# Node sums of a graph attention layer: first nodes kept apart in groups of 256 edges, in place of a running maximum over groups of 512

**Profile.** One profiled execution on the slowest core, in us unless ns is written; L12 is line 12 of the kernel. 1 busy time (PEld: TensorE's weight loads), 2 busy tenths in 40 slices (PEclk: granted clock), 3 DMA queues, 4 the chain that ended last, 5 costly groups with the idle time before them and its releaser, 6 DMA issues. The chain is left out here.

```text
span 3442.3 us, 58198 instructions
## 1 busy us (share of the span) xinstructions
PE 2580.7 (75%) x12388; PEld 1889.9 (55%) x12388; DVE 2501.0 (73%) x6274; ACT 1362.9 (40%) x4046; POOL 2306.6 (67%) x2236
## 2 busy tenths in 40 slices
PE   3775677787877877777777777787777777769979
PEld 1443555565555655555555555555555555546658
DVE  3666677777777777777777777778778777776634
ACT  1342334344443444444344444344334433336610
POOL 4442777777777777777777777777777777736610
PEclk8997788888889888988888888879889887789979
DMA  7431433333434343333333343334333343422217
GB/s 168 119 86 48 107 99 99 99 104 103 106 98 105 97 104 101 103 102 101 102 102 98 101 105 100 101 102 105 104 96 102 101 105 102 105 60 85 85 47 205
DMA packets 236217, 349.57 MB, mean 102 GB/s; under 512 B 105327, under 2 KB 172065, under 8 KB 235943
## 3 DMA queue, kind: packets, MB, share of 16 engines
q0 software_dynamic: 89088, 254.35, 27.8%
q1 hardware_dynamic: 127766, 71.02, 8.5%
q10 hardware_dynamic: 19214, 22.91, 2.1%
HBM read 298.82 MB, written 49.27 MB: 101 GB/s over the span
## 5 line engine op out<-in xcount | busy, mean ns | idle before, releaser
L748 POOL DMA_INDIRECT ring<-h_tab,recb x1792 | 1900.3, 1060 | 697.6 <-issue 542.3
L820 PE MATMUL pB_P<-ring,oh 128*125 128x273 f32 x3584 | 1001.4, 432 | 6.1 <-DVE ring L1161 5.7
L820 PEld LDWEIGHTS pB_P<-ring,oh 128*125 128x125 f32 x3584 | 719.4, 207 | 174.3 <-DVE ring L1161 7.1
L1161 DVE TENSOR_TENSOR ring<-ring 128x1024 f32<-128x1024 f32 x448 | 548.8, 1227 | 70.2 <-ACT ring L973 66.0
L939 ACT ACTIVATE part<-pB_P 125x273 f32<-125x273 f32 x448 | 177.2, 397 | 761.0 <-PE pB_P L820 760.9
L782 PE MATMUL pB_O<-ident,oh 128*125 128x128 f32 x1792 | 349.9, 341 | 56.5 <-DVE oh L1029 56.4
L813 PE MATMUL pB_T<-ident,asc 128*32 128x128 f32 x448 | 84.8, 323 | 366.8 <-ACT asc L955 366.8
L921 ACT ACTIVATE ohT<-pB_O 125x512 bf16<-125x512 f32 x448 | 257.4, 593 | 199.1 <-PE pB_O L782 196.2
L782 PEld LDWEIGHTS pB_O<-ident,oh 128*125 128x125 f32 x1792 | 285.4, 233 | 69.7 <-issue 53.0
L813 PEld LDWEIGHTS pB_T<-ident,asc 128*32 128x32 f32 x448 | 39.0, 107 | 420.0 <-ACT asc L955 413.4
L1090 DVE TENSOR_TENSOR part<-part,ww 125x264 f32<-125x264 f32 x452 | 193.6, 428 | 59.4 <-ACT ww L1012 59.4
(11 more groups left out here) (301 smaller groups left out, 4420.3 us busy)
## 6 DMA issues: line engine op xcount, KB each, us to landing
ring<-h_tab,recb POOLq DMA_INDIRECT x1792
swT_d<-swT ACTq DMA_DIRECT2D x50, 250.0 KB, 2.2
swT<-swT_d SPq DMA_DIRECT2D x50, 250.0 KB, 2.8
penb<-pen SPq DMA_DIRECT2D x448, 16.0 KB
recb<-rec SPq DMA_DIRECT2D x448, 8.0 KB
xnT_d<-xnT SPq DMA_DIRECT2D x52, 125.0 KB, 1.9
xm<-xnT_d SPq DMA_DIRECT2D x52, 125.0 KB, 2.3
h_tab<-acc SPq DMA_DIRECT2D x50, 128.9 KB
```

The lines of the kernel that those rows point to most:

```text
L748: pool.indirect_dma_start(out=ring[u][:, g * T + t, 0:ROW], out_offset=None, in_=h_tab[:, :], in_offset=bass.IndirectOffsetOnAxis(ap=recs[ ...
L820: last = t_.matmul(psP[g % 2][0:P, 0:MW], oh[u][:, g * T + t, :], ring[u][:, g * T + t, :], start=(t == 0), stop=(t == T - 1))
L1161: d.tensor_tensor(rv[:, q, :, 0:C], rv[:, q, :, 0:C], rv[:, q, :, C:CW].broadcast_to([128, T, H, C]), ALU.mult).then_inc(S["msg_ready"], 1)
```

**Timings so far.**

| | us |
|---|---|
| time, median of 3 runs (lowest to highest) | 3448.99 (3436.87 to 3455.71) |
| profiled execution, its time | 3444.16 |
| profiled execution, its span | 3442.3 |
| TensorE matmul busy (share of the span) | 2580.7 (75%) |
| VectorE busy | 2501.0 (73%) |
| GpSimd busy | 2306.6 (67%) |
| ScalarE busy | 1362.9 (40%) |
| mean busy share of the DMA engines, 1500 to 2400 us | 0.39 |

**Computes.**

```python
def gnn(x, edge_index, W, att_src, att_dst, bias):
    loops = jnp.arange(n)
    src, dst = jnp.concatenate([edge_index, jnp.stack([loops, loops])], axis=1)
    h = (x @ W).reshape(n, H, C)
    a_src = jnp.sum(h * att_src, axis=-1)
    a_dst = jnp.sum(h * att_dst, axis=-1)
    alpha = leaky_relu(a_src[src] + a_dst[dst], 0.2)
    amax = segment_max(alpha, dst, num_segments=n)
    ex = jnp.exp(alpha - amax[dst])
    denom = segment_sum(ex, dst, num_segments=n)
    msg = h[src] * (ex / (denom[dst] + 1e-16))[:, :, None]
    return segment_sum(msg, dst, num_segments=n).reshape(n, H * C) + bias
...
xn = layernorm(x)
x = x + gnn(xn, ...) + mix(xn, ...)
x = x + ffn(layernorm(x), ...)
```

**Patch.** Groups now hold up to 256 edges, eight to a batch: 832 groups in 104 batches, still sixteen gathers to a batch. A group's edges that belong to its first node go to a column of their own, the 126th of the one-hot matrix; so every other node has all its edges in one group, and a group's sums are plainly added to the window's sums. The 126th row of each group's result goes to DRAM, and a new stage, `continued`, joins these 832 rows per node with the row of the node's self-loop, under a common maximum, and scatters them back. The first stage also writes a self-loop row for every node, and the third stage combines these rows with the window's sums. The transposed one-hot matrix is no longer made by TensorE: the destinations are loaded by a DMA that broadcasts them over 125 partitions, and ScalarE forms the matrix by an absolute difference and a relu. Two elementwise operations of `mix` move from GpSimd to VectorE.

```diff
...
 NT = N // P
 KD = D // 128
-CW = C + 1
-ROW = H * CW
+ROW = D + H
+SROW = ROW + H
 W1C = NT + 1
-T = 4
+P1 = P + 1
+T = 2
 GE = 128 * T
-NG = 448
+NG = 832
+J = -(-NG // 128)
 assert NG >= -(-E // GE) + NT
-B = 4
+B = 8
 NB = NG // B
 HALF = E // P
...
+                sp.dma_start(h_tab[bass.ds(t * P, P), :], hst[:, u, 0:ROW]).then_inc(tab_out[u], 16)
+                sp.wait_ge(self_ready, t + 1)
+                sp.dma_start(node_d[bass.ds(t * P, P), :], srow[:, u, :]).then_inc(tab_out[u], 16)
...
             def projected(t, q, u):
                 act.wait_ge(h_done, t + 1)
-                act.wait_ge(x_read, t + 1)
-                s.activation(acc[:, bass.ds(t, 1), :].rearrange("p a n -> p (a n)"), psH[0][0:P, 0:ROW], ACT.Copy).then_inc(h_saved, 1)
+                act.wait_ge(tab_out[u], q * 32 + 32)
+                s.activation(hst[:, u, :], psH[0][0:P, 0:SROW], ACT.Copy).then_inc(h_saved, 1)
+                s.activation(srow[:, u, 0:D], psH[0][0:P, 0:D], ACT.Copy)
...
+            def self_logits(t, q, u):
+                dve.wait_ge(ad_saved, t + 2)
+                d.tensor_tensor(srow[:, u, ROW:], hst[:, u, D:ROW], hst[:, u, ROW:], ALU.add).then_inc(self_steps, 1)
+                dve.wait_ge(self_steps, t + 1)
+                d.scalar_tensor_tensor(srow[:, u, ROW:], srow[:, u, ROW:], SLOPE, srow[:, u, ROW:], ALU.mult, ALU.max).then_inc(self_ready, 1)
...
             def edge_loads(b, u):
-                for g in range(B):
-                    e0 = sp.value_load(sched[0:1, 0, bass.ds(b * B + (B + g), 1)], min_val=0, max_val=E)
+                e0s = nc.values_load_multi_w_load_instructions(sched[0:1, 0, bass.ds(b * B + B, B)], engines=(sp.engine,), min_val=0, max_val=E)[1]
+                for g, e0 in enumerate(e0s):
                     sp.dma_start(recs[u][:, g, :], rec[bass.ds(e0, GE), :].rearrange("(p t) f -> p (t f)", t=T)).then_inc(rec_in[u], 16)
+                for g, e0 in enumerate(e0s):
                     sp.dma_start(pens[u][g * H:(g + 1) * H, :], pen[bass.ds(e0, GE + 1)].partition_broadcast(H)).then_inc(pen_in[u], 16)
+                    sp.dma_start(dstb[u][:, g, :], dstf_d[bass.ds(e0, GE)].partition_broadcast(P)).then_inc(dst_in[u], 16)
             for u in range(2):
...
-                def mixed():
-                    pool.wait_ge(S["n2_ready"], n + 1)
-                    nc.gpsimd.tensor_tensor(n2s[:], n2[:], rows[:, 1, :], ALU.mult).then_inc(S["n2_scaled"], 1)
-                    pool.wait_ge(S["n2_scaled"], n + 2)
-                    pool.wait_ge(S["mo_free"], n + 1)
-                    pool.wait_ge(xr_in[j], nk * 16 + 16)
-                    nc.gpsimd.tensor_tensor(mo[j][:], n2s[:], xr[j][:], ALU.add).then_inc(S["mo_ready"], 1)
-                if not isinstance(b, int):
-                    gather(b + 2, k + 1, u, mixed if n is not None and u == 1 else None)
+                if not (isinstance(b, int) and b >= NB - 2):
+                    gather(b + 2, k + 1, u)
...
-            def onehots_T(b, u):
...
-                    for t in range(T):
-                        last = t_.transpose(psO[g % 2][0:P, t * 128:(t + 1) * 128], oh[u][:, g * T + t, :], ident[:])
...
+            def group_nodes(b, k, u):
+                pe.wait_ge(rec_in[u], k * (16 * B) + 16 * B)
+                t_.matmul(psC[:, 128:128 + B], ident[:, 0:1].broadcast_to([128, 128]), edge_f32(u, 1)[:, :, 0], start=True, stop=True).then_inc(S["cn_done"], 1)
+            def logits_at_nodes(b):
+                if not (isinstance(b, int) and b == 0):
+                    pe.wait_ge(S["ad_summed"], b)
+                pe.wait_ge(S["ad_staged"], b + 1)
+                for c in range(2):
+                    pe.wait_ge(S["ohT_ready"], b * 2 + c + 1)
+                    for i in range(c * BT // 2, (c + 1) * BT // 2):
+                        la = t_.matmul(psE[:, i * AW:(i + 1) * AW], ohT[:, i, :], adst[:, i // T, :], start=True, stop=True)
+                la.then_inc(S["adE_done"], 1)
             def logits_T(b):
                 pe.wait_ge(S["asc_ready"], b + 1)
+                pe.sem_inc(v["apart"], 1)
                 for t in range(T):
                     la = t_.transpose(psT[0:HB, t:GE:T], asc[:, t, :], ident[:])
                 la.then_inc(S["asT_done"], 1)
             def main(b, u, g):
-                pe.wait_ge(S["msg_ready"], b * B + g + 1)
-                pe.wait_ge(S["part_saved"], b * B + g + 1)
+                if g % 2 == 0:
+                    pe.wait_ge(S["msg_ready"], b * BH + g // 2 + 1)
+                pe.wait_ge(S["part_saved"], b * B + (B + g - 1 if g < 2 else B + g - 2))
                 for t in range(T):
-                    last = t_.matmul(psP[g % 2][0:P, 0:MW], oh[u][:, g * T + t, :], ring[u][:, g * T + t, :], start=(t == 0), stop=(t == T - 1))
...
-            def onehots_T(b, groups):
-                for g in groups:
-                    act.wait_ge(S["ohT_done"], b * B + g + 1)
-                    s.activation(ohT[g % 2][:], psO[g % 2][0:P, :], ACT.Copy).then_inc(S["ohT_saved"], 1)
...
+            def apart_from_nodes(b, k, u, c):
+                if c == 0:
+                    act.wait_ge(S["nodes_ready"], b + 1)
+                    act.wait_ge(dst_in[u], k * (16 * B) + 16 * B)
+                for g in range(c * BH, (c + 1) * BH):
+                    la = s.activation(dstb[u][:, g, :], dstb[u][:, g, :], ACT.Abs, bias=nodes[:, g:g + 1])
+                la.then_inc(S["apart_ready"], 1)
+            def onehots_T(b, u, c):
+                act.wait_ge(S["apart_ready"], b * 2 + c + 1)
+                s.activation(ohT[:, c * BT // 2:(c + 1) * BT // 2, :].rearrange("p (g t) q -> p g t q", t=T),
+                             dstb[u][:, c * BH:(c + 1) * BH, :].rearrange("p g (q t) -> p g t q", t=T),
+                             ACT.Relu, scale=-1.0, bias=epsc[0:P, 3:4]).then_inc(S["ohT_ready"], 1)
+            def save(b, g):
+                if g % BH == 0:
+                    h = g // BH
+                    act.wait_ge(cont_out[h], b * 16 + 16)
+                act.wait_ge(S["part_added"], b * B + g + 1)
                 act.wait_ge(S["main_done"], b * B + (2 * B + g + 1))
-                s.activation(part[u][:, g, :], psP[g % 2][0:P, 0:MW], ACT.Copy).then_inc(S["part_saved"], 1)
+                s.activation(part[:, g, :], psP[BANK[g]][0:P1, 0:MW], ACT.Copy).then_inc(S["part_saved"], 1)
+            def save_rows(b, h):
+                act.wait_ge(S["part_saved"], b * B + (B + (h + 1) * BH))
+                act.dma_start(cont_d[bass.ds(b * B + h * BH, BH), :].rearrange("(a g) n -> a g n", a=1), part[P:P1, h * BH:(h + 1) * BH, :]).then_inc(cont_out[h], 16)
...
-            def onehots(b, u):
...
-                for g in range(GD):
-                    d.tensor_tensor(oh[u][:, g * T:(g + 1) * T, :], iota_d[:].unsqueeze(1).broadcast_to([128, T, P]),
-                                    dloc[:, g, :].unsqueeze(2).broadcast_to([128, T, P]), ALU.is_equal).then_inc(S["oh_ready"], 1)
...
+                dst = edge_f32(u, 1)
+                cn = psC[:, 128:128 + B]
+                dve.wait_ge(S["cn_done"], b + 1)
+                d.tensor_tensor(past[:], dst, cn.unsqueeze(2).broadcast_to([128, B, T]), ALU.subtract)
+                d.tensor_copy(cn_all[:, bass.ds(b * B + 1, B)], cn)
+                d.tensor_tensor(under[:], dst, wbase[:, bass.ds(b * B, B)].unsqueeze(2).broadcast_to([128, B, T]), ALU.subtract).then_inc(S["place_steps"], 1)
...
+            def placed(b):
+                dve.wait_ge(S["place_steps"], b * 2 + 1)
+                d.scalar_tensor_tensor(dloc[:], past[:], 1.0e6, under[:], ALU.mult, ALU.min).then_inc(S["place_steps"], 1)
+            def onehots(b, u, i):
+                if i == 0:
+                    dve.wait_ge(S["place_steps"], b * 2 + 2)
+                q = slice(4 * i, 4 * i + 4)
+                d.tensor_tensor(oh[u][:, q, :], iota_d[:].unsqueeze(1).broadcast_to([128, 4, P1]),
+                                dloc[:].rearrange("p g t -> p (g t)")[:, q].unsqueeze(2).broadcast_to([128, 4, P1]), ALU.is_equal)
...
+            def added(b, i, w):
+                dve.wait_ge(S["part_saved"], b * B + (i + 1))
+                dve.wait_ge(S["part_added"], b * B + i)
+                a = acc[:, bass.ds(w[i - BH], 1), :].rearrange("p a n -> p (a n)")
+                d.tensor_tensor(a, a, part[0:P, i % B, :], ALU.add).then_inc(S["part_added"], 1)
...
-            def presence(b, u):
-                dve.wait_ge(S["part_saved"], b * B + 2)
-                d.tensor_scalar(pm[:], part[u][:, :, MW - 1:MW], 1.0, BIG, ALU.subtract, ALU.mult).then_inc(S["pm_ready"], 1)
...
-            def new_maximum(b, w, g):
-                if g == 0:
-                    dve.wait_ge(S["sg_ready"], b + 1)
-                else:
-                    dve.wait_ge(S["m_steps"], b * (3 * B) + 3 * g)
-                d.tensor_tensor(mns[:, g, :], running(w, g), sg[:, g, :], ALU.max).then_inc(S["m_steps"], 1)
-            def old_under_new(b, w, g, u):
```

(147 more changed lines are left out.)

528 lines of the change are left out of this document (300 added, 228 removed).

**Predicted.** The prediction took GpSimd to bound the edge stage: 370 us gained there, less 95 us added in the joining, first and third stages, is 275, with 25 allowed for new waits. It predicted 3200 us, between 3080 and 3340.

**After the run.** Run time went up by 2.2%.

| | before | after |
|---|---|---|
| time, median (lowest to highest) | 3452.35 (3436.87 to 3456.11, 4 runs) | 3525.60 (3518.57 to 3529.91, 4 runs) |
| profiled execution: time, span | 3444.16, 3442.3 | 3529.22, 3527.5 |
| from the first gather to the last | 2684.8 | 2622.9 |
| ahead of the first gather | 342.7 | 380.9 |
| from the last gather to the third stage (end of the last batches; after, the join too) | 32.6 | 61.9 |

The change made the kernel slower: the ratio is 1.0219, with a 95% interval of 1.0181 to 1.0257. In the traces the gathers' stretch became 62 us shorter, the other three 38, 29 and 80 us longer, which is the 85 us between the spans. Of the 61.9 us after, the join itself took some 39.

The account below looks back on a forecast made before the run.

Parts of the forecast that it names:

- The step that failed: Edge stage: the other engines should stay below GpSimd's pace of 22 us a batch, so 1664 gathers take 2330 us.
- 25 us for all new waits: Whole kernel: an allowance of 25 us for new waits, set against the sum of 275 us less.
- forecast at 14 us a batch: Edge stage, ScalarE: its work was estimated to rise to 14 us a batch from 10.
- 370 less 25: Edge stage: 370 us gained, from some 2700 us to 2330 us, and 25 us allowed for new waits.
- The price of a gather with its pause and small waits: Edge stage, GpSimd: 1.40 us for each of 1664 gathers, 2330 us in all.
- the two named gains: Edge stage, GpSimd: 128 fewer gathers save 177 us; moving two operations of `mix` away saves 121 us.
- The third stage was mis-sized: Third stage: estimated to take 10 us more.
- First stage and join: First stage: 25 us more for the second stored row; serial joining stage: 60 us more for transfers, products, scans, barriers.
- the forecast's balance: Whole kernel: 370 - 95 = 275 us less, with 25 us allowed for new waits.
- The other side that the forecast named: Edge stage: a batch's serial chain and broadcast loads take 26 us, GpSimd waits for slots, about 3500 us; slower: 0.06.

**Why the prediction was wrong.**

The forecast was 3200 us and faster; the kernel took 3525.6, 1.0219 times the time before (1.0181 to 1.0257).

**The main cause of the slower time** is the broadcast that replaced TensorE's transposes: 1 MB a batch, written to 125 partitions, and carried, as its packets and its semaphore show, by five of the sixteen DMA engines. With the one edit that it writes 128 partitions the kernel took 3366.0 us, 0.9755 of the time before, 160 us less than with 125. While its packets were in flight, there were at most five at once 90% of the time with 125 partitions, and eight or more a third of the time with 128, and a batch's burst fell from 17.0 to 9.8 us. The Trainium skill, page DMA: Bandwidth & Descriptors, section Why a DMA increments its semaphore by 16 and not by 1, states that a transfer uses the largest number of engines up to 16 that divides the outermost sizes of both sides; worked out from that rule it is 5 for 125 and 16 for 128. The trace agrees: besides the packets, a broadcast's semaphore rose in 6.0 steps with 125 partitions, one at the issue and five later, and in 15.8 with 128.

**How five busy engines cost the others.** With only the broadcast's data cut to one partition, the stretch of the gathers fell by 209 us; 165 of them came back by the 128 partitions, and 44 are left for the bytes themselves and what else the cut removed. The cost has several faces. ScalarE waited for the broadcast itself, 77 us of 900, and not at all without its data; SyncE stood 94 us for a store behind it, against 54 without the data; and where ScalarE waited for a batch's gathers, they landed 5.0 us after the last one was issued, against 1.9 without the data. Each looked like the cause in a table of waits. With ScalarE's wait removed the stretch lost 9 us, with SyncE's 59, with both 62: the same slow transfers then ended another wait. With ScalarE's gone, GpSimd's waits for index loads rose from 18 to 55 us; with both gone, the gathers still landed after 5.3 us and GpSimd waited 87 us for ring slots, against 23 without the data. That a gather's part on those five engines comes last is the likely reason for the late landing; the traces don't say on which engine a packet ran, so that much is inferred.

**The step that failed** is that, with every other engine busy for less than GpSimd's 22 us a batch, the stage would go by the gathers, with 25 us for all new waits. The engines' busy times did stay below: VectorE's busy time fell from 691 to 538 us in 900, and ScalarE's, forecast at 14 us a batch, was 472.4 / 900 x 25.2 = 13.2. But the budget counted engines and left the DMA out, whose busy share rose from 0.39 to 0.57, and whose 36 MB more in 900 us had a price: a batch's burst took 17.0 of 25.2 us on its five engines. The gathers' stretch was to fall by 345 us (370 less 25) and fell by 62.

**The price of a gather with its pause and small waits, 1.40 us, was too low by the forecast's own rows.** In the kernel before it is (900 - 43.7) / 594 = 1.44 us without the operations of `mix`, which makes 2399 us for 1664 gathers and not 2330. Put otherwise, the two named gains, 177 us for 128 fewer gathers and 121 for those operations, make 298 us; the other 72 of the 370 had no row behind them. With the broadcast's data cut GpSimd was the bound again, as the forecast had it, and a gather took 2414.2 / 1664 = 1.45 us in all, 84 us more than the 2330.

**The third stage was mis-sized:** 80 us more and not 10. With SyncE no longer waiting there until the slice weights' store had landed, the stage fell from 461.8 to 422.1 us: the loads of the nodes' own rows now stand behind that wait in the same queue. The other 40 us weren't taken apart by an edit. With that wait gone a tile of the stage's loop takes 5.09 us for 4.42 in the kernel before, and GpSimd's operations make up a third of the chain of work that ends last there, where before it was 96% TensorE; each tile has a further operation of 0.81 us on VectorE and one of 0.75 on GpSimd.

**First stage and join:** the first stage took 38 us more and not 25. From the last gather to the third stage it was 29 us more where 60 were forecast: the join took 39 us, and the end of the last batches became 10 us shorter, which nobody forecast. Together they came near by errors that cancel.

The sum: 283 us missed in the stretch of the gathers, 70 in the third stage, 13 in the first, less 31 in the join, is 335, the distance between the forecast's balance (250 us gained) and the 85 us lost between the spans.

**The other side that the forecast named, a chain with more steps and broadcast loads at 26 us a batch and about 3500 us, came about at 25.2 us and 3525.6,** with the waits for ring slots that it named (121.8 us of 900, 9.7 before); but the number of steps wasn't what made it: with the same steps and only the data of the broadcast cut the kernel took 3320.1 us. It had been given a chance of 0.06, though the broadcast was by far the largest new transfer of the stage.

**What didn't hold as a cure.** Issuing the broadcasts a batch earlier, with SyncE's wait for the store dropped too, took ScalarE's wait away and gave 3497.3 us, with a stretch of the gathers 38 us longer than without that store's wait alone: SyncE then waited only 8.0 us of 900, and GpSimd 61.8 us for index loads. Putting ScalarE's part that waits behind its exponentials gave 3563.1 us. In ScalarE's queue the broadcasts made it 4339.9 us. The Trainium skill, page DMA: Bandwidth & Descriptors, section Issuing engines are not separate DMA queues, says that transfers issued from several engines run on the same sixteen and save only issue time. The trace agrees that the transfers were no better spread (at most five packets at once 94% of the time, a burst of 15.2 us), and shows issue time as a loss: in the batch looked at eight issues held ScalarE for 7.8 us.

**What to carry to other kernels.**

When a change trades an engine's work for a transfer, put the transfer into the budget as an engine of its own: bytes a batch, over how many DMA engines, against the batch's time. Write a large broadcast over 128 partitions even where 125 are used; here three unread partitions were worth 160 us of 3526. Tiles of 125 partitions, as the stores of `mix`, showed the same six steps of the semaphore, but no run widened one. When taking away a wait only makes the next one longer, stop removing waits and cut the data of the suspected transfer, with issues and order unchanged: here that one run pointed at the data, where the edits of waits and order each moved the wait elsewhere.

**What was not expected of the hardware.**

- 125 and 128 partitions differ by 2.4% in bytes and by 17.0 to 9.8 us in the burst of a batch.
- The engines of a transfer can be counted in a trace by the steps of its semaphore: 6.0 for 125 partitions, 15.8 for 128, 8.9 for 8, 2.0 for one.
- With the broadcast on five engines the issues behind it became longer: on SyncE those of the penalties rose from 0.28 to as much as 2.1 us (at most 0.51 with 128 partitions); on ScalarE one of the broadcast's own took 4.8 us, in which that engine computed nothing.
- A gather's own instruction was no longer under this traffic (1058 ns, 1068 before), only its landing was later (5.0 us after the last of a batch, 2.8 before, where ScalarE waited for it); the busy time of GpSimd doesn't show it.
